# Attention on one core: x and residual in four buffers, the reciprocals turned into the projection's bank, VectorE's statistics behind the fourth maximum

**Profile.** The page is one execution under the profiler, slowest core; times in us unless marked ns, Lnnn a source line. Parts: engine busy times, 40 slices in busy tenths (PEclk is TensorE's granted clock), DMA queues, the critical chain, the costliest instruction groups (busy, mean ns, idle before and its releaser), DMA issues. The chain is left out here.

```text
span 4494.1 us, 121554 instructions
## 1 busy us (share of the span) xinstructions
PE 4084.1 (91%) x35360; PEld 3364.3 (75%) x35360; DVE 2974.4 (66%) x10981; ACT 3164.0 (70%) x6214; POOL 1884.9 (42%) x3120
## 2 busy tenths in 40 slices
PE   7999999999999999999799958999969996799998
PEld 5777777677777777677577748999857785699997
DVE  4665665665666665665699924777769996177778
ACT  4666666666666666666699935777769996377777
POOL 4333343333333334333344402555554442055556
PEclk8999999999999999999899979999989998899999
DMA  4555555555555555555388879999636776999984
GB/s 115 142 142 147 143 142 146 143 142 146 145 142 144 145 141 145 146 142 136 109 232 234 232 251 344 334 341 334 215 122 204 229 230 208 351 340 334 334 293 137
DMA packets 728658, 910.16 MB, mean 203 GB/s; under 512 B 49056, under 2 KB 413088, under 8 KB 724384
## 3 DMA queue, kind: packets, MB, share of 16 engines
q1 hardware_dynamic: 728480, 908.26, 67.5%
HBM read 471.87 MB, written 234.88 MB: 157 GB/s over the span
## 5 line engine op out<-in xcount | busy, mean ns | idle before, releaser
L251 DVE TENSOR_REDUCE at_row_max<-at_bank_s 128x2 f32<-128x512 f32 x1024 | 701.8, 685 | 293.2 <-PE at_bank_s L368 293.0
L317 ACT ACTIVATE at_pT<-at_bank_sT 128x512 f32<-128x512 f32 x1024 | 581.8, 597 | 42.2 <-PE at_bank_sT L380 35.7
L380 PE MATMUL at_bank_sT<-at_packed 128*128 128x256 f32 x2048 | 520.8, 336 | 0.7 <-ACT at_pT L317 0.5
L225 POOL TENSOR_TENSOR at_var_eps<-at_mean_var,at_eps 128x2 f32<-128x2 f32 x256 | 50.4, 197 | 1083.4 <-DVE at_mean_var L298 1083.4
L324 ACT ACTIVATE at_parts<-at_bank_kq 128x1024 fp32r<-128x1024 f32 x256 | 262.3, 1024 | 303.2 <-PE at_bank_kq L404 303.2
L368 PE MATMUL at_bank_s<-at_packed 96*128 96x256 f32 x2048 | 425.4, 307 | 10.4 <-DMA at_packed<-at_parts 1.0
L219 POOL TENSOR_SCALAR at_xn<-at_x_in,at_mean_var,at_rstd 128x128 f32<-128x128 f32 x512 | 404.1, 798 | 0.5
L292 DVE RECIPROCAL at_recip<-at_bank_o 128x8 f32<-128x8 f32 x256 | 53.1, 208 | 521.7 <-PE at_bank_o L453 521.7
L380 PEld LDWEIGHTS at_bank_sT<-at_packed 128*128 128x128 f32 x2048 | 328.5, 190 | 43.7 <-issue 2.0
L337 ACT ACTIVATE at_heads<-at_bank_o 128x512 f32<-128x512 f32 x256 | 152.8, 597 | 280.1 <-PE at_bank_o L388 280.1
L368 PEld LDWEIGHTS at_bank_s<-at_packed 96*128 96x128 f32 x2048 | 313.8, 191 | 41.7 <-issue 22.4
(11 more groups left out here) (206 smaller groups left out, 11428.9 us busy)
## 6 DMA issues: line engine op xcount, KB each, us to landing
at_packed<-at_parts SPq DMA_DIRECT2D x1024, 192.0 KB, 3.3
ab<-po_ab_out SPq DMA_DIRECT2D x16, 4096.0 KB, 23.3
to_a_in<-ab SPq DMA_DIRECT2D x128, 512.0 KB, 5.2
to_b_in<-ab SPq DMA_DIRECT2D x128, 512.0 KB, 6.8
ab<-pi_ab_out SPq DMA_DIRECT2D x16, 4096.0 KB, 23.6
ti_a_in<-ab SPq DMA_DIRECT2D x128, 512.0 KB, 5.1
ti_b_in<-ab SPq DMA_DIRECT2D x128, 512.0 KB, 6.9
at_x_in<-in_x SPq DMA_DIRECT2D x256, 128.0 KB, 2.9
```

Source lines behind the costliest of these rows:

```text
L251: nc.vector.tensor_reduce(row_max[s.buf(0)][:, :, h], bank_s[h % 2][:].rearrange("p (t k) -> p t k", t=QT), AX_X, ALU.max).then_inc(row_ma ...
L317: nc.scalar.activation(pT[s.buf(-1)][pair][:, t, :, :].rearrange("p h q -> p (h q)"), bank_sT[t][:], ACT.Exp, scale=SCALE).then_inc(p_set, 1)
L380: last = nc.tensor.matmul(bank_sT[t][:, i * T:(i + 1) * T], packed[b][:, h, KEYS, t * P:(t + 1) * P], packed[b][:, h, QUERIES, :], start=T ...
```

**Old kernel.**

| | us |
|---|---|
| median of 3 runs | 4492.9 |
| lowest to highest | 4492.31 to 4498.38 |
| the profiled execution's own time | 4495.93 |
| its span in the profile | 4494.1 |

**Computes.**

```python
# x: (1, 256, 256, 128); 4 heads of 32; everything float32
zn  = (x - mean(x)) * rsqrt(var(x) + 1e-5) * ln_g + ln_b
q, k, v = split(zn @ w_qkv + b_qkv)            # per row of x, per head
attn = softmax(q @ k.T / sqrt(32))             # 256 x 256 per row and head
x = x + (attn @ v) @ w_proj + b_proj
# layer 1, unchanged here
for outgoing in (True, False):
    z = z + triangle_multiplication(z, outgoing)
```

**Change tried.** Rings: `x_in` and `x_res` have four buffers in place of two, and their loads wait for work two rows further back. The work behind the reciprocals moves by a slot, so a row leaves the pipeline one slot later (`BEHIND` 5 for 4). The turned reciprocals go to the second half of `bank_v`, which the projection uses too, in place of `bank_o`.

```diff
-        x_in = [sb(f"x_in{i}", [P, QT, D]) for i in range(2)]
+        x_in = [sb(f"x_in{i}", [P, QT, D]) for i in range(4)]
-        x_res = [sb(f"x_res{i}", [P, QT, D]) for i in range(2)]
+        x_res = [sb(f"x_res{i}", [P, QT, D]) for i in range(4)]
-        AHEAD, BEHIND, LOOP_FROM = 5, 4, 8
+        AHEAD, BEHIND, LOOP_FROM = 5, 5, 8
...
# SyncE
-                        wait(sp, x_bias_set, s.row(-2))
+                        wait(sp, x_bias_set, s.row(-4))
...
-                        wait(sp, xn_set, s.row(4))
+                        wait(sp, xn_set, s.row(3))
...
# VectorE
                     maximum(0)
+                    maximum(1)
                     if s.has(-3):
-                        dve.wait_ge(recip_turned, s.row(-2))
-                        wait(dve, proj_done, s.row(-3))
-                        nc.vector.tensor_tensor(attT[:], bank_o[:, SUM], heads[:, OUT], ALU.mult).then_inc(att_set, 1)
-                    maximum(1)
+                        dve.wait_ge(sums_turned, s.row(-2))
+                        nc.vector.reciprocal(recip[:], ...).then_inc(recip_set, 1)
+                    if s.has(-4):
+                        dve.wait_ge(proj_done, s.row(-3))
+                        dve.wait_ge(x_bias_set, s.row(-3))
+                        nc.vector.tensor_tensor(y[b][:], ..., x_bias[b][:], ALU.add).then_inc(y_set, 1)
+                    maximum(2)
                     (lo part of keys and queries, as before)
-                    maximum(2)
-                    (y of s-3)
+                    maximum(3)
                     (bn_stats of s+4)
-                    maximum(3)
+                    if s.has(-3):
+                        dve.wait_ge(recip_turned, s.row(-2))
+                        wait(dve, proj_done, s.row(-3))
+                        nc.vector.tensor_tensor(attT[:], bank_v[:, QT * D:2 * QT * D], heads[:, OUT], ALU.mult).then_inc(att_set, 1)
                     (high and low part of the maxima)
-                    if s.has(-2):
-                        dve.wait_ge(sums_turned, s.row(-1))
-                        nc.vector.reciprocal(recip[:], ...).then_inc(recip_set, 1)
                     (bn_aggr of s+4)
...
# ScalarE
+                    exps(0)
                     (hi part of keys and queries)
-                    exps(0)
...
                     exps(3)
-                    (copy of bank_o to heads)
                     (negative maxima to packed)
+                    (copy of bank_o to heads)
                     (copy of v)
...
# TensorE
                     scores(0)
-                    (recip turned into bank_o)
                     (keys and queries)
+                    scores(1)
                     scoresT(0)
-                    scores(1)
-                    (projection of s-3)
+                    (sums of s-3 turned)
                     scoresT(1)
+                    (projection of s-4)
                     scores(2)
+                    scoresT(2)
                     scores(3)
-                    scoresT(2)
                     (xn turned)
                     scoresT(3)
+                    if s.has(-3):
+                        pe.wait_ge(recip_set, s.row(-2))
+                        if s.has(-4):
+                            pe.wait_ge(y_set, s.row(-3))
+                        ...
+                        (recip turned into bank_v)
                     if s.has(-2):
                         pe.wait_ge(p_set, s.row(-1) * UNITS)
-                        wait(pe, att_set, s.row(-2))
+                        wait(pe, recip_set, s.row(-2))
                         (weighted values, sums)
                     (maxima turned)
                     (v)
-                    (sums of s-2 turned)
```

More of the change, by code:

```diff
@@ L94, in attention_layer @@
         w_loaded, consts_set, w_gained, w_mm, w_set = (sem(n) for n in ("w_loaded", "consts_set", "w_gained", "w_mm", "w_set"))
-        x_loaded, res_loaded, y_stored = ([sem(f"{n}{i}") for i in range(2)] for n in ("x_loaded", "res_loaded", "y_stored"))
+        x_loaded, res_loaded = ([sem(f"{n}{i}") for i in range(4)] for n in ("x_loaded", "res_loaded"))
+        y_stored = [sem(f"y_stored{i}") for i in range(2)]
         packed_moved = [sem(f"packed_moved{i}") for i in range(4)]
@@ L153, in slot @@
                 def slot(sp, s):
-                    if s.has(-4):
-                        sp.wait_ge(y_set, s.row(-3))
-                        sp.dma_start(out_v[s.row(-4)], y[s.buf(-4)][:]).then_inc(y_stored[s.buf(-4)], 16)
+                    if s.has(-5):
+                        sp.wait_ge(y_set, s.row(-4))
+                        sp.dma_start(out_v[s.row(-5)], y[s.buf(-5)][:]).then_inc(y_stored[s.buf(-5)], 16)
                     if s.has(2):
@@ L164, in slot @@
                     if s.has(-1):
-                        wait(sp, x_bias_set, s.row(-2))
-                        sp.dma_start(x_res[s.buf(-1)][:], x_v[s.row(-1)]).then_inc(res_loaded[s.buf(-1)], 16)
+                        wait(sp, x_bias_set, s.row(-4))
+                        sp.dma_start(x_res[s.buf(-1, 4)][:], x_v[s.row(-1)]).then_inc(res_loaded[s.buf(-1, 4)], 16)
                     if s.has(5):
-                        wait(sp, xn_set, s.row(4))
-                        sp.dma_start(x_in[s.buf(5)][:], x_v[s.row(5)]).then_inc(x_loaded[s.buf(5)], 16)
+                        wait(sp, xn_set, s.row(3))
+                        sp.dma_start(x_in[s.buf(5, 4)][:], x_v[s.row(5)]).then_inc(x_loaded[s.buf(5, 4)], 16)
                 all_slots(sp, slot)
@@ L209, in slot @@
                         wait(pool, zT_done, s.row(2))
-                    if s.has(-2):
[L211 to L214, removed]
+                    if s.has(-3):
+                        b, b4 = s.buf(-3), s.buf(-3, 4)
+                        pool.wait_ge(res_loaded[b4], (s.turn(-3, 4) + 1) * 16)
+                        wait(pool, y_set, s.row(-4))
+                        nc.gpsimd.tensor_tensor(x_bias[b][:], x_res[b4][:], proj_bias[:].rearrange("p (a c) -> p a c", a=1).to_broadcast([P, QT, D]),
                                                 ALU.add).then_inc(x_bias_set, 1)
@@ L218, in slot @@
                         for t in range(QT):
-                            last = nc.gpsimd.tensor_scalar(xn[b][:, t, :], x_in[b][:, t, :], mean_var[b][:, t, 0:1], rstd[b][:, t:t + 1],
+                            last = nc.gpsimd.tensor_scalar(xn[b][:, t, :], x_in[s.buf(3, 4)][:, t, :], mean_var[b][:, t, 0:1], rstd[b][:, t:t + 1],
                                                            ALU.subtract, ALU.mult)
@@ L254, in slot @@
                     maximum(0)
+                    maximum(1)
                     if s.has(-3):
-                        dve.wait_ge(recip_turned, s.row(-2))
-                        wait(dve, proj_done, s.row(-3))
-                        nc.vector.tensor_tensor(attT[:], bank_o[:, SUM], heads[:, OUT], ALU.mult).then_inc(att_set, 1)
-                    maximum(1)
+                        dve.wait_ge(sums_turned, s.row(-2))
+                        nc.vector.reciprocal(recip[:], bank_o[:, SUM].rearrange("p (t h d) -> p t h d", t=QT, h=H)[:, :, :, 0]).then_inc(recip_set, 1)
+                    if s.has(-4):
+                        b = s.buf(-4)
+                        dve.wait_ge(proj_done, s.row(-3))
+                        dve.wait_ge(x_bias_set, s.row(-3))
+                        wait(dve, y_stored[b], s.turn(-4) * 16)
+                        nc.vector.tensor_tensor(y[b][:], bank_v[:, QT * D:2 * QT * D].rearrange("p (t c) -> p t c", t=QT), x_bias[b][:],
+                                                ALU.add).then_inc(y_set, 1)
+                    maximum(2)
                     if s.has(2):
@@ L266, in slot @@
                                                 parts[b][:, K_HI:Q_HI + 1:Q_HI - K_HI, :].bitcast(F32), ALU.subtract).then_inc(lo_split, 1)
-                    maximum(2)
[L268 to L274, removed]
+                    maximum(3)
                     if s.has(4):
                         b = s.buf(4)
-                        dve.wait_ge(x_loaded[b], (s.turn(4) + 1) * 16)
+                        dve.wait_ge(x_loaded[s.buf(4, 4)], (s.turn(4, 4) + 1) * 16)
                         for t in range(QT):
-                            last = nc.vector.bn_stats(stats[b][:, t, :], x_in[b][:, t, :])
+                            last = nc.vector.bn_stats(stats[b][:, t, :], x_in[s.buf(4, 4)][:, t, :])
                         last.then_inc(stats_set, 1)
-                    maximum(3)
+                    if s.has(-3):
+                        dve.wait_ge(recip_turned, s.row(-2))
+                        wait(dve, proj_done, s.row(-3))
+                        nc.vector.tensor_tensor(attT[:], bank_v[:, QT * D:2 * QT * D], heads[:, OUT], ALU.mult).then_inc(att_set, 1)
                     if s.has(0):
@@ L289, in slot @@
```

(43 more changed lines are left out.)

**Effect.** The edit saved 5.1% of the run time.

The changed kernel took 4265.0 us (median of 4 runs, 4263.98 to 4267.8) against 4493.7 us: a ratio of 0.9493, 95% interval 0.948 to 0.9506, or 228.6 us less. The forecast was 4343 us with a range of 4280 to 4420, so the direction was right and the gain was larger than the range allowed.

The account below looks back on a forecast made before the run. TensorE was taken to bound the attention. Waits worth 0.81 us a slot (207 us), less 0.2 us of new waits, left about 154 us, some 150 after the longer tail: 4343 us, range 4280 to 4420.

Parts of the forecast that it names:

- TensorE bounds the attention: In the attention TensorE is the limit: busy 473.04 of 500 us at full clock, against VectorE 301 and ScalarE 334.
- The three named waits: TensorE's weight loads wait for normalised x (44.6 us), reciprocals (19.5) and copied heads (14.9): 79.0 us in 800, all recoverable.
- The cause of the wait for the normalised x: Before GpSimd's normalisation: statistics end behind the reciprocal and a residual load waits for its buffer; GpSimd can begin about 1 us earlier.
- New waits of 0.2 us a slot: Allowance for waits coming back, such as TensorE's last transposed scores needing exponential 1, now behind ScalarE's high part (1.02 us).
- The other named place, VectorE up to the maxima: VectorE's work from maximum to split of maxima runs without a gap up to TensorE's turning of the maxima; just fits.
- The sum: Over 256 slots: 0.81 us saved less 0.2 us new waits, about 154 us, some 150 after the longer tail.
- The strongest way to the other side: VectorE's moved work ends after TensorE's weighted sums, maxima come late; waits 1.0 us a slot, about 4545 us; slower had 0.06.
- The triangle layers stay as they are: The triangle layers, outside the attention, were expected to be unchanged.

**Why the prediction was wrong.**

The measured change is a sum of four steps, each from a run or a difference of two runs. They lie on one path from the kernel before to the changed one, so they add up by construction; taken in another order a step can be worth another sum:

| part | us |
|---|---|
| residual used a slot later | -106 |
| way back spread over the next slot, with turned reciprocals in the projection's bank | -224 |
| statistics behind the fourth maximum | -12 |
| new order of scores, transposed scores and exponential 0 | +113 |
| sum (measured: -228.6) | -229 |

The main cause of the measured 228.6 us is the way back, 224 us: with the residual's slot alone the kernel took 4387.6 us, with the way back as well 4163.2 us. The second is the residual's slot, 106 us. The new order takes a third of both away. The way back was measured on top of the residual's slot, and never alone. The 12 us are the weakest of the four: in the profiled executions about half of them lie in the attention.

**TensorE bounds the attention: right in that each gain shows as a shorter distance between TensorE's matmuls, but read from the wrong number.** The forecast took a busy share of 95% as full. Its matmul spans are longer than the distance between them, so a gap shorter than that tail does not show as idle. The kernel with the residual's slot alone shows 494.71 us of 500:

```profile
1000.00:1500.00 500.00, 494.71 (x5260) 371.17 (x5255) 316.68 (x896) 349.75 (x578) 205.31 (x320) 1.00 0.60 152
```

and yet the kernel with the new way back, the statistics moved and the old order put 14% more matmuls through the same 500 us (5979 for 5260). The Trainium skill, "Perfetto Trace Analysis", section "Identifying the Most-Contended Engine", warns of this number: matmul busy % "is not a good measure of how close you are to roofline", and MFU and the busy share of the weight loads are to be read in its place. The runs agree on both shares: the weight loads' busy time was 351.50 us before, 371.17 with the residual's slot, 387.84 after and 413.48 with the old order, and it divides by the rows done in that stretch to 5.7 to 5.8 us a row every time.

**The three named waits are worth 0.81 us a slot, 207 us: the step that failed.** The waits did go. But the parts that removed them gained 106 + 224 = 330 us, 1.29 us a slot. The residual's part was sized well (0.46 us a slot by its wait, 0.41 measured). The way back was not: 0.35 us by the named waits, 0.88 measured. By the matmuls' starts, 0.3 us of the difference was in the profile as "issue" ahead of the weight loads of keys and queries and of scores and was left out of the sum, 0.12 us had no line at all, and 0.14 us came from groups away from the turning of sums and reciprocals. Why TensorE stood in the "issue" stretches is not shown; they went with the way back.

**The cause of the wait for the normalised x: half wrong.** The forecast gave two, statistics behind the reciprocal and a residual load waiting for its buffer. With bn_aggr ahead of the reciprocal alone the kernel took 4494.9 us for 4493.8: no gain. With two buffers of x and residual put back in the changed kernel it took 4266.0 for 4265.0 us: no gain from buffers. In the kernel before, the load did not wait for its buffer: it was issued 0.18 us behind the packing transfers, without a wait of the queue. What counted is that GpSimd meets the residual ahead of the normalisation, in the slot after the one in which the load is issued behind the packing transfers; using it a slot later removed 106 us with two buffers.

**New waits of 0.2 us a slot: the place was right, the reason and the size were not.** The forecast named the transposed scores behind the second exponential, and that is where TensorE now stands: from xn turned to transposed scores 3 it is 0.72 us for 0.17 with the old order, of which the scores and transposed scores ahead give back 0.12. With the old order put back in the changed kernel it took 4151.6 us, so the term is 113 us, 0.44 a slot. The reason given was the high part, which now stands between exponentials 0 and 1. But the second exponential ends 2.46 us after the start of transposed scores 0 with either order. What changed is TensorE's own work in that time, which the forecast had set at about as long: by the groups' lengths it is 2.03 us against the 2.58 us between transposed scores 0 and 3, because scores 1 had moved out of it. The other named place, VectorE up to the maxima, did fit: the profile of the changed kernel names no wait there.

**The sum.** Two terms were too small and pulled apart: 330 us (342 with the statistics) for 207, and 113 for 51. The difference, 229 for about 150, put the time 15 us below the range. The strongest way to the other side, late maxima, did occur without the new way back: the residual's slot with the new order and the statistics' new places took 4552.5 us, slower than before. No run took TensorE's order and ScalarE's order apart, so what either is worth without the other stays open.

**The triangle layers stay as they are: right.** The last 2253 us of the changed kernel have busy times within 0.5% of the last 2254 us before on every engine.

**What to carry over.**

Size what a wait on TensorE is worth by the distance of matmul starts per unit of work, compared with the shortest distance the same group shows elsewhere, and by the weight loads' share. The waits with a named engine are not all of it: add the weight loads' "issue" lines, and expect short gaps without a line. When an engine's chain meets a load ahead of something urgent, look first whether the load waits for its buffer or is issued late; where it is issued late, using it a slot later can do what more buffers do not. Before moving one engine's work ahead, count what it leaves uncovered: here scores 1 had filled the time of the other engine's chain. When a change bundles a new order with a new pipeline split, run each alone: here the order took back 113 of 342 us.

**What the runs showed of the hardware.**

- A busy share of 500.00 of 500 us on TensorE and one of 494.71 belong to kernels whose rows take 6.87 and 7.80 us with the same matmuls at the full granted clock.
- The group of four fp32 matmuls for v has a duration of 0.71 us in the profile whether the group behind it follows 0.67 us after its start, because it waits, or 0.46 us.
- The residual's load (128 KB) took 3.2 us from issue to landing in the kernel before. A slot more for it was worth 106 us there; four buffers in place of two changed the changed kernel from 4266.0 to 4265.0 us.
